# State-space block with experts on eight cores: B products of seven states of the first scan through a diagonal matmul

**Profile.** The page is one execution under the profiler, slowest core; times in us unless marked ns, Lnnn a source line. Parts: engine busy times, 40 slices in busy tenths (PEclk is TensorE's granted clock), DMA queues, the critical chain, the costliest instruction groups (busy, mean ns, idle before and its releaser), DMA issues.

```text
span 150.2 us, 2754 instructions; the slowest of 8 cores (147.4 to 150.2 us)
## 1 busy us (share of the span) xinstructions
PE 109.8 (73%) x538; PEld 70.6 (47%) x540; DVE 126.8 (84%) x302; ACT 99.3 (66%) x232; POOL 87.9 (59%) x86
## 2 busy tenths in 40 slices
PE   5599999999560039143955786578999999999960
PEld 1244333333110012113844765466458778879950
DVE  2456988988999999999899879998999989487872
ACT  3025858657999986999998997739048862432350
POOL 4304603399999999794997996999633000021043
PEclk9999999999996555555699689999999999999998
DMA  3740002999993895479100007793000000000002
GB/s 76 142 162 0 2 0 29 149 336 297 286 406 137 234 359 247 170 202 343 38 0 0 2 0 63 61 105 58 4 2 0 0 0 4 2 0 0 7 0 70
DMA packets 7260, 15.00 MB, mean 100 GB/s; under 512 B 534, under 2 KB 5270, under 8 KB 6220
## 3 DMA queue, kind: packets, MB, share of 16 engines
q1 hardware_dynamic: 7244, 14.83, 36.8%
HBM read 14.47 MB, written 0.36 MB: 99 GB/s over the span
## 4 chain that ended last, share of the span: by engine, by line
PE 47%; ACT 23%; issue 12%; DVE 11%; DMA 2%; ACTq 1%; POOL 1%; DVEq 0%; POOLq 0%; SPq 0%
PE HT L1044 9%; PE G L1056 7%; DVE hs L1305 5%; PE HT L879 5%; ACT Y L748 4%; PE Y L846 4%; PE HT L856 3%; ACT HT L734 3%; PE HT L911 2%; DMA gates<-tap_line 2%; PE CB L1056 2%; PE G L846 2%; DVE hc L1326 2%; ACT CB L748 2%; ACT G L748 2%
## 5 line engine op out<-in xcount | busy, mean ns | idle before, releaser
L562 POOL TENSOR_TENSOR db<-dtu,b_bc 128x1024 f32<-128x1024 f32 x9 | 21.2, 2377 | 1.7 <-DMA b_bc<-b_rows 1.7
L846 PE MATMUL Y<-fw,hc 128*128 128x128 f32 x128 | 20.9, 300 | 0.0
L846 PEld LDWEIGHTS Y<-fw,hc 128*128 128x128 f32 x128 | 17.4, 158 | 2.6 <-issue 1.3
L596 POOL TENSOR_TENSOR db<-dtu,b_bc 128x768 f32<-128x768 f32 x9 | 16.6, 1855 | 1.3 <-DVE dtu L1250 1.3
L1044 PE MATMUL HT<-xn1T,w_sb 128*128 128x384 f32 (+1 forms) x64 | 16.5, 383 | 0.3 <-ACT xn1T L771 0.3
L734 ACT ACTIVATE early<-dt,rw 128x128 f32<-128x128 f32 (+1 forms) x40 | 16.0, 466 | 0.0
L800 ACT ACTIVATE hT<-HT 128x384 f32<-128x384 f32 x16 | 7.8, 490 | 9.8 <-PE HT L1044 9.8
L1305 DVE TENSOR_TENSOR_SCAN hs<-HT,db 128x770 f32<-128x770 f32 x8 | 14.0, 1751 | 0.3 <-issue 0.3
L1305 DVE TENSOR_TENSOR_SCAN hs<-early,G 128x770 f32<-128x770 f32 x7 | 12.3, 1750 | 2.2 <-ACT db_last L829 1.5
L1056 PE MATMUL G<-w_sb,hT 128*128 128x128 f32 x96 | 12.8, 278 | 0.0
L502 POOL TENSOR_TENSOR rs_r<-rs_r,neg_half 128x3 f32<-128x3 f32 (+1 forms) x2 | 1.4, 708 | 18.3 <-DVE rs_r L1100 18.3
(11 more groups left out here) (221 smaller groups left out, 279.3 us busy)
## 6 DMA issues: line engine op xcount, KB each, us to landing
b_bc<-b_rows SPq DMA_DIRECT2D x6, 1024.0 KB, 9.3
w_sb<-w SPq DMA_DIRECT2D x2, 1024.0 KB, 18.7
b_bc<-b_rows SPq DMA_DIRECT2D x2, 512.0 KB, 6.8
b_bc<-b_rows SPq DMA_DIRECT2D x3, 256.0 KB, 5.3
trow<-c_rows SPq DMA_DIRECT2D x4, 192.0 KB, 7.7
rw<-rest_w SPq DMA_DIRECT2D x1, 513.5 KB, 6.5
dtu<-c_rows SPq DMA_DIRECT2D x1, 512.0 KB, 11.6
u_own<-c_rows SPq DMA_DIRECT2D x1, 512.0 KB, 15.1
```

Of the source, the lines that this page charges most:

```text
L562: last = gp.tensor_tensor(halves(big(db, s)), halves(dtu[BEFORE][:, :]), b_bc[:, s * T:(s + 1) * T].unsqueeze(1).to_broadcast([P, H, T]), ...
L596: gp.tensor_tensor(halves(flat_db(n))[:, :, 1:], of_sub(dtu[OWN], j), part(b_bc[:, s * T:(s + 1) * T], j).unsqueeze(1).to_broadcast([P, H, ...
L846: return mm(dst, src, first("ident"), start=start, stop=stop, is_transpose=True)
```

**Old kernel.**

| | before |
|---|---|
| device time, 3 runs | median 152.5 us, lowest 152.05 us |
| profiled execution | 152.18 us, span of its slowest core 150.2 us |
| spans of the 8 cores | 147.4 to 150.2 us |
| busy, share of the span | PE 73%, DVE 84%, ACT 66%, POOL 59% |
| first scan (step 0 starts, step 15 starts) | 64.7 us, 97.0 us |
| DVE busy | 64 to 68: 4.00; 68 to 72: 3.51; 72 to 76: 3.79; 76 to 80: 4.00; 80 to 84: 3.83; 84 to 88: 3.32; 88 to 92: 3.16; 92 to 97: 4.83 us |
| ACT busy | 64 to 68: 3.91; 68 to 72: 4.00; 80 to 84: 3.98; 84 to 88: 4.00; 88 to 92: 4.00 us |
| granted clock (1.00 is 2.4 GHz) | 0 to 34: 1.00; 48 to 72: 0.50; 72 to 76: 0.77; 76 to 84: 1.00; 84 to 88: 0.57; 88 to 105: 1.00 |

**Computes.**

```python
x1 = x + layernorm(mamba(layernorm(x)))      # d_model 128, inner 256, 16 states, 4 taps, dt rank 64
out = x1 + layernorm(ffn(x1))                # 8 experts, top 2, d_ff 256
# in mamba:
xn = x * rsqrt(mean(x*x) + 1e-6) * norm_scale
u, z = split(xn @ in_proj_w + in_proj_b)
u = silu(causal_depthwise_conv1d(u))
dt = clip(softplus((u @ dt_in_w + dt_in_b) @ dt_out_w + dt_out_b + dt_bias), 0.001, 0.1)
b, c = tanh(u @ b_proj_w + b_proj_b), tanh(u @ c_proj_w + c_proj_b)
da = exp(dt[..., None] * -exp(a_log))
db = (dt * u)[..., None] * b[:, :, None, :]  # for each state: dt*u of a channel times B of the token
h_t = da_t * h_(t-1) + db_t                  # one recurrence for each channel and state
y = sum over states of h * c + u * d
out = (y * silu(z)) @ out_proj_w + out_proj_b
```

**Change tried.** For the same seven states ScalarE now writes B of each block of 128 tokens on a diagonal (identity times B, 128x128, one for each of three blocks) instead of scaling 128x256 of dt*u, and TensorE multiplies dt*u of the block by that diagonal into G with a plain float32 matmul instead of a transpose. There are four buffers for a state's diagonals instead of two for a state's scaled dt*u. The lead column of these states is a matmul of the carry with a diagonal of has_before, made once by ScalarE, instead of a copy on ScalarE; TensorE now waits for the scan two steps back itself. In the front, the projection to dt and the spread of B's first state use all 128 rows of the array (the added rows are zeros), the first row of zero products is 10 instead of 6, and 2 more stand ahead of the projection to rank, B and C of the earlier tokens.

```diff
--- before.py
+++ after.py
@@ -184,7 +184,8 @@
 
         dtu_by_token = zf[:, 0:SW[0]]
         b_by_token = zf[:, SW[0]:SW[0] + ST[0] * states]
-        db_by_token = [th[:, 0:SW[0]], gates[:, 0:SW[0]]]
+        b_diagonal = [buf[:, k * SUB[0]:(k + 1) * SUB[0]] for buf in (th, gates) for k in range(H)]
+        before_diagonal = gates[:, SW[0]:SW[0] + P]
         decay_beside = early[:, 0:RUN[0]]
         ysb = [trow[:, H * AT[j]:H * AT[j] + SW[j]] for j in range(SUBS)]
         g = [gates[:, H * AT[j]:H * AT[j] + SW[j]] for j in range(SUBS)]
@@ -242,8 +243,8 @@
         ones_ready, row_cleared = sem("ones_ready"), sem("row_cleared")
         warm_ready, table_loaded, last_open = sem("warm_ready"), sem("table_loaded"), sem("last_open")
         z_done, z_curved, zs2_ready, ud_ready = (sem(n) for n in ("z_done", "z_curved", "zs2_ready", "ud_ready"))
-        b_turned, b_turned_taken, dtu_turned, dtu_turned_taken, db_scaled, first_set, db_turned = (
-            sem(n) for n in ("b_turned", "b_turned_taken", "dtu_turned", "dtu_turned_taken", "db_scaled", "first_set",
+        b_turned, b_turned_taken, dtu_turned, dtu_turned_taken, diagonal_laid, before_laid, db_turned = (
+            sem(n) for n in ("b_turned", "b_turned_taken", "dtu_turned", "dtu_turned_taken", "diagonal_laid", "before_laid",
                              "db_turned"))
         b_stored = [sem(f"b_stored{c}") for c in range(2)]
         b_first, b_first_taken = sem("b_first"), sem("b_first_taken")
@@ -517,6 +518,7 @@
             gp.memset(c3[0:B_AT, :], 0.0)
             gp.memset(neg_half[:, :], -0.5)
             gp.memset(bcT[OWN][0:rank, :], 0.0)
+            gp.memset(bcT[BEFORE][0:rank, :], 0.0)
             gp.memset(act_const[:, 0:1], o1)
             gp.memset(act_const[:, 1:2], o2)
             gp.memset(u_plain[:, T:T + HALO], 0.0)
@@ -702,6 +704,7 @@
                 act.wait_ge(b_turned, 1)
                 ac.activation(b_by_token.rearrange("p (t s) -> p t s", s=states),
                               tiles(HT[:, 0:SUB[0]])[:, :, B_AT:B_AT + states], ACT.Copy).then_inc(b_turned_taken, 1)
+                ac.activation(before_diagonal, first("ident"), ACT.Copy, scale=first("has_before")).then_inc(before_laid, 1)
 
             def take_dtu_by_token():
                 act.wait_ge(dtu_turned, 1)
@@ -710,16 +713,15 @@
                     last = ac.activation(dtu_by_token[:, a:b], Y[:, a:b], ACT.Copy)
                 last.then_inc(dtu_turned_taken, 1)
 
-            def scale_db(n):
+            def lay_diagonal(n):
 
                 k = TRANSPOSED_B.index(n)
                 act.wait_ge(b_turned_taken, 1)
-                act.wait_ge(dtu_turned_taken, 1)
-                if k >= len(db_by_token):
-                    act.wait_ge(db_turned, k - len(db_by_token) + 1)
+                if k >= len(b_diagonal):
+                    act.wait_ge(db_turned, k - len(b_diagonal) + 1)
                 for t in range(ST[0]):
-                    ac.activation(db_by_token[k % 2][:, t * inner:(t + 1) * inner], dtu_by_token[:, t * inner:(t + 1) * inner],
-                                  ACT.Copy, scale=b_by_token[:, t * states + n:t * states + n + 1]).then_inc(db_scaled, 1)
+                    ac.activation(tile(b_diagonal[k % len(b_diagonal)], t), first("ident"),
+                                  ACT.Copy, scale=b_by_token[:, t * states + n:t * states + n + 1]).then_inc(diagonal_laid, 1)
 
             def dtu_to_psum():
                 act.wait_ge(dtu_ready, 1)
@@ -805,7 +807,7 @@
             pieces += [(*WHEN["relu"][e], relu(e)) for e in range(n_exp)]
             act.wait_ge(dt_ready, 2 * H)
             SAVE = 2
-            SCALE_LEAD = 3
+            DIAGONAL_LEAD = 3
             for n in range(STEPS):
                 j, s = divmod(n, states)
                 if n not in TRANSPOSED_B and made_by_pool(n) < SLOTS:
@@ -817,11 +819,9 @@
                     act.wait_ge(db_vector, len(VECTOR_HALF))
                 if n == states + OPEN:
                     act.wait_ge(last_open, 1)
-                if not j:
+                if not j and n not in TRANSPOSED_B:
                     act.wait_ge(share_done, s + 1)
                     first_in = ac.activation(halves(flat_db(n))[:, :, 0:1], carry_of(n), ACT.Copy, scale=first("has_before"))
-                    if n in TRANSPOSED_B:
-                        first_in.then_inc(first_set, 1)
                 m = n - SAVE
                 if 0 <= m < states:
 
@@ -832,9 +832,9 @@
                 last.then_inc(da_done, 1)
                 if n == 1:
                     take_dtu_by_token()
-                    scale_db(TRANSPOSED_B[0])
-                if n + SCALE_LEAD in TRANSPOSED_B[1:]:
-                    scale_db(n + SCALE_LEAD)
+                    lay_diagonal(TRANSPOSED_B[0])
+                if n + DIAGONAL_LEAD in TRANSPOSED_B[1:]:
+                    lay_diagonal(n + DIAGONAL_LEAD)
                 run(pieces, n - states - ACT_LEAD, n - states - ACT_LEAD + 1)
             run(pieces, states - ACT_LEAD, LAST + 1)
 
@@ -894,17 +894,18 @@
             def spread_b_first():
                 pe.wait_ge(bc_taken, 1)
                 pe.wait_ge(rank_taken, 1)
-                mm(GB[:, :], first("ident", B_AT, 1)[B_AT:B_AT + states, :].to_broadcast([states, P]), bcT[BEFORE][B_AT:B_AT + states, :],
+                mm(GB[:, :], first("ident", B_AT, 1).to_broadcast([P, P]), bcT[BEFORE][:, :],
                    start=True, stop=True).then_inc(b_first, 1)
 
             def project_dt(c):
                 pe.wait_ge(rank_taken, c + 1)
+                pe.wait_ge(ones_ready, 1)
                 for h in range(H):
-                    mm(half(GU[c], h), rest("w_dt", h * P, P)[0:rank, :], dtr[0:rank, :],
+                    mm(half(GU[c], h), rest("w_dt", h * P, P), dtr[:, :],
                        start=True, stop=True).then_inc(dtx_done, 1)
 
             pe.wait_ge(warm_ready, 1)
-            keep_clock(6, half(Y, 1))
+            keep_clock(10, half(Y, 1))
             pe.wait_ge(line_loaded, 16)
             pe.wait_ge(ones_ready, 1)
             for k in range(0, taps * inner, T):
@@ -916,6 +917,7 @@
             project_u(BEFORE, 1)
             keep_clock(2, half(Y, 1))
             transpose_x(OWN)
+            keep_clock(2, half(Y, 1))
             project_rcb(BEFORE)
             keep_clock(5, half(Y, 1))
             project_dt(BEFORE)
@@ -949,13 +951,17 @@
             def turn_db(n):
 
                 k = TRANSPOSED_B.index(n)
-                pe.wait_ge(first_set, k + 1)
+                pe.wait_ge(dtu_turned_taken, 1)
+                pe.wait_ge(before_laid, 1)
+                pe.wait_ge(share_done, n + 1)
+                pe.wait_ge(scan_done, n - 1)
+                mm(halves(flat_db(n))[:, :, 0:1], before_diagonal, carry_of(n), start=True, stop=True)
                 for t in range(ST[0]):
-                    pe.wait_ge(db_scaled, ST[0] * k + t + 1)
+                    pe.wait_ge(diagonal_laid, ST[0] * k + t + 1)
                     for h in range(H):
                         at = h * (1 + SUB[0]) + 1 + t * P
-                        last = transpose(flat_db(n)[:, at:at + P],
-                                         db_by_token[k % 2][:, t * inner + h * P:t * inner + (h + 1) * P])
+                        last = mm(flat_db(n)[:, at:at + P], dtu_by_token[:, t * inner + h * P:t * inner + (h + 1) * P],
+                                  tile(b_diagonal[k % len(b_diagonal)], t), start=True, stop=True)
                 last.then_inc(db_turned, 1)
 
             def spread_c(n):
@@ -1180,6 +1186,7 @@
                                                first("nscale"), first("win", 0, inner), ALU.mult, ALU.mult)
 
             ve.memset(tap_row, 0.0).then_inc(row_cleared, 1)
+            ve.memset(dtr[rank:P, :], 0.0)
             ve.memset(tap_ones, 1.0).then_inc(ones_ready, 1)
             stats_x(BEFORE)
             dve.wait_ge(rows_loaded, 16)
```

**Estimate beforehand.** The prediction took VectorE as the limit in the first scan. From 152.5 us it summed minus 0.8 (lighter ScalarE), plus 0.5 (heavier TensorE) and minus 1.2 (front) to 151.0 us, range 148.9 to 152.9.

**Effect.** Change in run time: -1.2%.

The changed kernel takes 150.44 us (median of 4 runs, 150.28 to 150.77). Before, in the same comparison, four runs took 152.01, 152.05, 152.50 and 274.34 us, a median of 152.28; the last is left out of the ratio. The ratio is 0.9882, 95% interval 0.9854 to 0.9911, which is 1.2% or some 1.7 us. The profiled execution took 150.54 us, its slowest core 148.7 us.

A forecast was written before the change was run, and what follows sets the result against it.

The forecast's parts named there:

- within 2%: Whole kernel: time within 2% of before, chance 0.75; faster by over 2% 0.17, slower by over 2% 0.08.
- ScalarE's load: First scan: scaling 2.1 us and lead copies 1.5 us lighter, extra diagonal 0.4 us; VectorE's end sees minus 0.8 us.
- room for longer products: First scan: TensorE waited 8.7 us ahead of 24 transposes for the lead column, so the heavier products have room.
- VectorE's shortfall in the scan: First scan, 64.7 to 97 us: VectorE's busy time falls only about 2.7 us short; perfect cure worth some 2.5 us.
- Plain products instead of transposes: First scan: six products take 1.35 us instead of 0.7, 2.7 at half clock; a step or two wait: plus 0.5 us.
- The half clock in the scan: First scan: half clock holds through most; five or six steps wait about 1 us each, front gains nothing: 156 us.
- The front: Front: ten zero products raise the clock earlier, shortening a chain by 1.5 us; two more cost up to 0.4: minus 1.2.
- the gap that delays the clock: Front: TensorE idles after six zero products until 5.96 us; filling nearly all of that should bring the clock's rise earlier.
- The two terms forecast for the scan: First scan: minus 0.8 us from lighter ScalarE and plus 0.5 us from heavier TensorE products.

**Why the prediction was right in its sum and wrong in parts of it.**

150.4 us came where 151.0 was forecast, range 148.9 to 152.9. The direction and "within 2%" held. The terms did not all hold, and the range reached up past 152.5, so a kernel with no gain at all would have been inside it.

**The main cause.** Before, the lead column of each state that goes through TensorE was a copy on ScalarE, and TensorE began its transposes only after it; ScalarE reached it late, behind decays and scalings (in one step 0.94 us after the scan two steps back had ended), while TensorE sat idle. The change lets TensorE write the lead column itself as soon as the scan two steps back has ended. With that alone, the old scaling and the old transposes kept, the kernel took 0.9877 of the time before (interval 0.9818 to 0.9936), the same as the whole change (0.9882), and the first scan fell from 36.3 to 35.0 us. VectorE's waits there for TensorE, 1.3 us on the mean core, were gone; those for ScalarE stayed at 1.3. With the diagonals and plain products but the lead copies left on ScalarE, the first scan took 38.8 us. The new B product is thus no gain by itself. In the whole change the earlier lead column is worth about 1.3 us of the mean core's scan, the plain products take 0.4 of it back, and the longer row of zero products at the start brings the latest cores forward.

**ScalarE's load, forecast as the source of the scan's gain: wrong step.** The prediction counted 3.6 us of lighter work on ScalarE and let VectorE see 1.2 of it. The sizes were right (0.388 us a block against 0.493; ScalarE is busy 28.1 us in the first scan instead of 31.6), the mechanism was not: VectorE's waits for ScalarE fell from 1.3 to 1.0 us only. With the lighter scaling and the plain products, but without the earlier lead column, the scan got 2.5 us longer. It treated the lead copy as 0.2 us of work; it was the release of TensorE, which waited 13.2 us for it before. The prediction read part of that wait (8.7 us) as room for longer products, not as a delay. It had read the core that was slowest, on which VectorE waited 0.5 us for TensorE; the other cores waited up to 2.5 us. (VectorE's shortfall in the scan, put at 2.7 us, is 2.6 by the busy times it was read from.)

**Plain products instead of transposes, forecast as plus 0.5 us: held.** A product is two instructions of 0.11 us each: a state's 12 took 1.58 us after, its six transposes 0.85 us before at the same level. At the 1.2 GHz level, where the first of the seven states falls, the 12 took 2.91 us, and VectorE waited 0.36 us for them. The first scan is 35.0 us with transposes and early lead columns, 35.4 with plain products and early lead columns. That 0.4 us is a net: VectorE's waits for TensorE rose from nothing to 0.8 us, and the lighter scaling, which came with the products, took 0.3 off its waits for ScalarE. The Trainium skill ("FP8 and Floating Point Precision", TensorE Precision Notes) says that true FP32 takes four passes through the array. The trace agrees in the price: at the 2.4 GHz level a float32 product of 512 columns took 0.96 us (two in 1.91), 4.4 times the 0.22 us of a bf16 product of zeros of the same width. The passes themselves are not in it, nor is the reason why a float32 transpose costs half of a product of the same size.

**The half clock in the scan, the way to the other side: it did not come.** TensorE's granted clock was 1.00 from 80 to 88 us on all cores, where it had been 0.62 to 0.95. The doubled work alone does not do that: with the same products behind late lead copies it was 0.79 to 0.81 on six of eight cores. Beside early lead columns the full clock bought nothing measurable, since with a clock of 0.79 there the transposes still ended in time. Before, the dip did cost: on the three cores where VectorE waited longest for TensorE (1.7 to 2.5 us), the longest wait (1.1 to 1.5 us) was for transposes that took 1.51 us instead of 0.85. What a cure of the dip alone would have given, with the lead copies left on ScalarE, was not tested. The Trainium skill ("TensorE: Matmul & The Clock Gate", Part 1) puts the direction so: "the default state is throttled, and activity releases the throttle"; the trace agrees on one core, 6.6 us of work in these 8 us with a clock of 1.00 after and 4.6 us with 0.79 before. From core to core it does not order them: before, 3.5 us of work stood with a clock of 0.95 and 5.9 us with 0.79.

**The front, forecast as minus 1.2 us: right for the late cores only.** On the core that was slowest before, six zero products at 0.45 us (0.42 was said) ended 1.75 us before the tap products could begin, and these ran at the 1.2 GHz level (3.75 us for four); with ten they took 1.91 us on that core, and the projection to rank, B and C started at 17.0 instead of 19.1 us. That it is the gap that delays the clock, as the prediction had it, is not shown: with six zero products a gap of 1.59 us was followed by four tap products in 1.96 us on one core, and one of 0.12 us by four in 3.44 us on another. But another core had them in 1.95 us before already, and two cores started this projection at 16.4 us, earlier than any does now. So the average core gained 0.3 us at this point and the latest one 2. The metric is the slowest core, so the narrower spread counts: the profiled slowest core stood 1.5 us above the mean before and 0.9 after. With the front's changes alone the mean core was 0.8 us faster and the standard deviation of the cores' spans halved, 0.51 us against 1.00; with only the ten zero products it was 0.4 us faster. Giving the projection to dt all 128 array rows brought nothing that could be seen. Reading one core, the slowest, as if it were all of them was the flaw of this step.

**The sum.** Scan alone minus 1.0 us and front alone minus 0.8 make minus 1.8 for the mean core; both together gave minus 1.4, without the added array rows and, on another chip, with them. The two terms forecast for the scan came to minus 0.3, and it got 0.8 us shorter; the front had been put higher than the mean core shows. The errors went against each other: that the total came within 0.6 us was luck.

What stays open: why the front alone gives the mean core 0.8 us when its projection starts only 0.3 us earlier and its first scan is 0.2 us shorter; and that each scan length is of one profiled execution, some on different chips, while the differences told here are 0.3 to 1.3 us.

**What to carry to other kernels.**

A tiny write that releases another engine is priced by when its engine reaches it in program order, not by its length; look for the waits of the idle engine that name it, and give that write to the engine that waits. Test the parts of a change apart: here the small part carried all of the scan's gain and the large one, halved work on one engine for doubled work on another, cost 0.4 us. Whether a wait of the idle engine costs anything is seen at the engine that is the limit, and on every core: here it waited 0.5 us on one and 2.5 on another. With the slowest of several cores as the metric, look at a stage's start on every core, since a fix can be worth 2 us on one and nothing on its neighbour.

**What the runs showed of the hardware.**

The granted clock column is not to be trusted at the start of an execution: it reads 1.00 from the first microsecond on, before and after, while zero products of 512 columns take 0.45 us each there and 0.22 us at 21 us (five in 1.08 us). How early the clock rises differs between cores that do the same. Two cores of the kernel before in one execution, core 0 and core 6, with the same zeros and the same gap of 1.0 us (start us, us, engine, line, ..., [idle before]):

```profile
5.49 1.95 PE L911 MATMUL HT<-gates,c_rest 128*128 128x512 f32 x4 [1.05 <-DMA gates<-tap_line]
```

```profile
5.45 3.53 PE L911 MATMUL HT<-gates,c_rest 128*128 128x512 f32 x4 [0.99 <-DMA gates<-tap_line]
```

A lead column of two values for each partition costs TensorE 0.35 us at the full level, against 0.25 us as a copy on ScalarE.
